# Low parts of the first two strips' transforms: a VectorE subtraction in place of a matmul and a ScalarE evacuation

**Profile.** How to read it: one execution, slowest core, us unless ns; L and a number is a source line. 1 busy time by engine, 2 the same in 40 slices (tenths; PEclk the granted TensorE clock), 3 DMA queues, 4 the chain that set the end, 5 groups by cost and what they waited for, 6 DMA issues and landing times.

```text
span 946.8 us, 10242 instructions; the slowest of 8 cores (939.5 to 946.8 us)
## 1 busy us (share of the span) xinstructions
PE 614.4 (65%) x3796; PEld 568.4 (60%) x3796; DVE 795.9 (84%) x846; ACT 420.8 (44%) x723; POOL 68.2 (7%) x83
## 2 busy tenths in 40 slices
PE   0000000000010499899999999999999999998996
PEld 0000000000010499899998999999999999998555
DVE  4887897888877617787899999999999999997887
ACT  0000000000010135656777778778678679675343
POOL 0000000000000000001022011110110110210001
PEclk9999999999999999999999999999999999999898
DMA  8999999999999322137499599797798897786367
GB/s 252 343 341 345 341 344 340 340 343 340 337 342 315 123 68 68 51 69 111 111 164 190 121 217 220 200 190 206 174 268 204 203 207 204 184 189 192 89 178 208
DMA packets 61493, 206.68 MB, mean 218 GB/s; under 512 B 27828, under 2 KB 29956, under 8 KB 41732
## 3 DMA queue, kind: packets, MB, share of 16 engines
q1 hardware_dynamic: 43348, 157.46, 49.5%
q0 software_dynamic: 18096, 48.57, 28.8%
HBM read 155.68 MB, written 25.17 MB: 191 GB/s over the span
## 4 chain that ended last, share of the span: by engine, by line
PE 46%; DMA 29%; DVE 17%; issue 5%; ACT 2%; SPq 1%; POOL 0%; DVEq 0%; ACTq 0%
DMA t_buf<-in_x_all 26%; PE ps L618 8%; DVE acc L1124 7%; PE ps L681 7%; PE ps L646 6%; PE ps L647 6%; PE ps L648 6%; DVE y L1050 5%; DMA acc<-tmp 3%; PE ps L713 2%; PE ps L631 2%; PE ps L714 2%; PE ps L717 2%; PE ps L715 2%; PE ps L716 2%
## 5 line engine op out<-in xcount | busy, mean ns | idle before, releaser
L1124 DVE SCALAR_TENSOR_TENSOR acc<-t_buf,taps,acc 128x2048 f32<-128x2048 f32 (+4 forms) x224 | 387.6, 1737 | 3.6
L618 PE MATMUL ps<-dft_s,xt 128*128 128x128 f32 x870 | 124.9, 281 | 248.4 <-DMA xt<-in_x_px 247.7
L1050 DVE BATCH_NORM_STATS2 y<-t_buf 128x6 f32<-128x512 f32 x384 | 236.9, 680 | 57.6 <-DMA t_buf<-in_x_all 57.1
L618 PEld LDWEIGHTS ps<-dft_s,xt 128*128 128x128 f32 x870 | 118.8, 196 | 254.7 <-DMA xt<-in_x_px 248.8
L774 ACT ACTIVATE bx_hi<-ps 128x384 fp32r<-128x384 f32 x145 | 71.9, 496 | 274.0 <-PE ps L618 270.3
L646 PE MATMUL ps<-wi_hi,bx_hi 128*128 128x384 f32 x435 | 160.0, 368 | 3.0 <-DVE tf L1103 1.6
L648 PE MATMUL ps<-wi_hi,bx_lo 128*128 128x384 f32 x435 | 147.9, 340 | 0.0
L647 PE MATMUL ps<-wi_lo,bx_hi 128*128 128x384 f32 x435 | 147.7, 340 | 0.0
L1103 DVE TENSOR_TENSOR tf<-ps,fil 128x384 f32<-128x384 f32 x145 | 80.0, 553 | 49.9 <-PE ps L648 48.2
L681 PE MATMUL ps<-dftt_s,tf 128*128 128x128 f32 (+1 forms) x816 | 106.4, 274 | 3.8 <-DVE tf L1103 3.8
L681 PEld LDWEIGHTS ps<-dftt_s,tf 128*128 128x128 f32 x816 | 103.1, 191 | 6.5 <-DVE tf L1103 6.4
(11 more groups left out here) (73 smaller groups left out, 592.5 us busy)
## 6 DMA issues: line engine op xcount, KB each, us to landing
t_buf<-in_x_all SPq DMA_DIRECT2D x94, 1024.0 KB, 15.9
xt<-in_x_px SPq DMA_DIRECT2D x72, 384.0 KB, 5.2
y<-in_x_own POOLq DMA_DIRECT2D x18, 1024.0 KB, 13.1
out<-y SPq DMA_DIRECT2D x18, 1024.0 KB, 7.5
tmp<-tmp POOLq DMA_DIRECT2D x12, 1024.0 KB, 9.1
acc<-tmp POOLq DMA_DIRECT2D x12, 1024.0 KB, 8.9
t_buf<-in_x_all SPq DMA_DIRECT2D x8, 256.0 KB, 16.1
y<-in_x_own POOLq DMA_DIRECT2D x3, 600.0 KB, 13.6
```

Of the source, the lines that this page charges most:

```text
L618: mm = nc.tensor.matmul(dft_bank(n)[:, k * P:(k + 1) * P], xt[:, u % XRING, q, k * P:(k + 1) * P], dft_s[:], start=(k == 0), stop=(k == KT ...
L1050: ins = nc.vector.bn_stats(bnst[:, at:at + 6], ring[:, n % RING, i * BN:(i + 1) * BN])
L1124: nc.vector.scalar_tensor_tensor(dst, src, weight, dst, ALU.mult, ALU.add).then_inc(tap[k], 1)
```

**Starting point.**

- time, median of 3 runs: 948.31 us (948.15 to 949.29)
- profiled execution: 948.57 us
- span of its slowest core: 946.8 us (cores: 939.5 to 946.8)
- VectorE (DVE) busy: 795.9 us, 84%
- TensorE (PE) busy: 614.4 us, 65%
- ScalarE (ACT) busy: 420.8 us, 44%

**Reference program.**

```python
def ref(x, fft_filter, w_in, w_dw, w_out):      # b=2, 384 channels, 256 x 256, P = 8
    t = jnp.einsum('bchw,oc->bohw', x, w_in)
    tp = t.reshape(b, hid, hb, P, wb, P)
    tf = jnp.fft.rfft2(tp, axes=(3, 5))
    tf = tf * fft_filter[None, :, None, :, None, :]
    t = jnp.fft.irfft2(tf, s=(P, P), axes=(3, 5)).reshape(b, hid, h, w)
    t = jax.lax.conv_general_dilated(t, w_dw, ..., feature_group_count=hid)   # 3 x 3, depthwise
    x1, x2 = t[:, :hid // 2], t[:, hid // 2:]
    g = jax.nn.gelu(x1, approximate=False) * x2
    return jnp.einsum('bchw,oc->bohw', g, w_out)

x = x + ref(group_norm(x), fft_filter, w_in, w_dw, w_out)    # 32 groups
```

**Modification.**

`LOW_BY_VECTOR` holds pairs 3 to 37. For these TensorE issues no `rest`, and ScalarE no `evacuate_rest`. VectorE instead reads the transform's bank, subtracts the high part and writes `bx_lo`, right behind the filter product of the pair three earlier. Pairs 0 to 2 and 38 to 144 are as before.

```diff
+LOW_BY_VECTOR = range(AHEAD, 2 * STRIP_PAIRS + NPAIR)
+
+def rests_before(n):
+
+    return n - len(range(LOW_BY_VECTOR.start, min(max(n, LOW_BY_VECTOR.start), LOW_BY_VECTOR.stop)))
...
             def rest(n):
 
-                if n >= PAIRS:
+                if n >= PAIRS or n in LOW_BY_VECTOR:
                     return
...
             def evacuate_rest(n):
 
-                if n >= PAIRS:
-                    return
-                act.wait_ge(rest_done, n + 1)
+                if n >= PAIRS or n in LOW_BY_VECTOR:
+                    return
+                act.wait_ge(rest_done, rests_before(n) + 1)
+                if n == LOW_BY_VECTOR.stop:
+
+                    act.wait_ge(lo_ready, n)
                 nc.scalar.activation(bx_lo[:, n % BXRING], dft_bank(n), ACT.Identity).then_inc(lo_ready, 1)
...
                 nc.vector.tensor_tensor(tf[:, n % TFRING], mix_bank(n), fil[:], ALU.mult).then_inc(tf_ready, 1)
+                low_part(n + AHEAD)
+
+            def low_part(n):
+
+                if n not in LOW_BY_VECTOR:
+                    return
+                dve.wait_ge(bx_ready, n + 1)
+                if n == LOW_BY_VECTOR.start:
+
+                    dve.wait_ge(lo_ready, n)
+
+                wait(dve, a_done, n - BXRING + 1)
+                nc.vector.tensor_tensor(bx_lo[:, n % BXRING], dft_bank(n), bx_hi[:, n % BXRING].bitcast(F32),
+                                        ALU.subtract).then_inc(lo_ready, 1)
```

**Estimate beforehand.** TensorE was taken to set the pace from about 335 to 460 us, VectorE from 360 us after the change; 120 us become about 114 to 115, less 2 to 3 us taken back, a 3 us gain: 945.3 us, range 940.5 to 950.0.

**Outcome.** The edit hardly moved the run time (-0.38%).

| | before | after |
|---|---|---|
| time, median of 6 runs | 948.80 us (947.59 to 950.39) | 945.02 us (943.94 to 945.80) |
| span of the profiled execution's slowest core | 946.8 us | 944.0 us |
| TensorE, VectorE, ScalarE busy | 614.4, 795.9, 420.8 us | 609.2, 811.3, 403.9 us |

The ratio is 0.9962, with a 95% interval of 0.9952 to 0.9973: 3.8 us less. Measured again in a later series, the ratio was 0.9974 (0.9961 to 0.9986), about 2.5 us less; the medians there were 946.42 and 948.55 us. Medians here count every run, while ratios and mean spans leave out the few slow ones, in which the cores of one die ran longer at a lower granted clock.

A forecast was written before the change was run, and what follows sets the result against it.

The forecast's parts named there:

- the sum: From 340 to 460 us, taking the busier of TensorE and VectorE per stretch, the 120 us become about 114 to 115.
- what was taken back for friction: 2 to 3 us off the gain, because VectorE's long tap operations and TensorE's banks wait for each other.
- The saving on TensorE: 35 matmuls of 334 ns leave TensorE in the two strips, 11.7 us.
- TensorE could do 20 us in 18.1: About 5.8 pairs fall in each 20 us stretch; without their matmuls TensorE needs 18.1 us for it.
- The load on VectorE: 35 added subtractions, each priced like the filter product at 554 ns: 19.4 us, 3.2 us more per 20 us stretch.
- VectorE took over as the limit: From 360 us on VectorE's 13.8 to 16.9 us per stretch become 17.0 to 20.1; a stretch keeps nothing to 2 us.
- The strongest way to the other side: Waits for ScalarE stay, 19.4 us meets some 15 us of room, second strip lengthens: near 951 us; chance of slower 0.22.

**Why the prediction came out right, and which of its sums did not hold.**

The prediction was 945.3 us, a gain of 3 us, and 945.02 us were measured, 3.8 us less than before (about 2.5 us in a second measurement). The direction holds, and so does the argument that the change pays where TensorE sets the pace and VectorE has room. The figure itself came out by luck: three steps of the sum were wrong, and with what was taken back for friction they cancelled.

**Main cause: the first strip gets shorter, the second does not.** From the filter product of pair 0 to that of pair 21 the kernel took 69.7 us and takes 67.1 (median of the cores), from pair 21 to pair 37 it took 57.3 us and takes 57.3. Inside the first strip, from pair 3 to pair 20, it took 58.55 us and takes 55.70, the same on every core to 0.1 us. From pair 37 to pair 105, where nothing was changed, it took 265.6 and takes 265.5 us, so the gain is carried on. The 2.6 us are also the gain in the mean span of the cores (943.1 before; 940.3 and 940.8 us in the two sets of the changed kernel). With the subtraction in the first strip alone the ratio was the same 0.9974 as with both strips on the same chip; in the second strip alone the kernel took 949.59 us where it had 948.37. That TensorE sets the pace here, with VectorE's idle time as the room, was the argument of the prediction; it holds for the first strip.

**The saving on TensorE was mis-sized: 11.7 us forecast, about 6 real.** The prediction multiplied the 35 matmuls by their duration of 334 ns. Matmuls overlap: from the start of the removed matmul to the start of the next one it was 331.43 to 331.61 us, 0.18 us (median of all 0.17), and 35 of them are 6.0 to 6.3 us. With the matmuls out, ScalarE's 35 copies left in and no subtraction on VectorE the kernel took 942.34 us, 6.0 us less than before, so the gain is the matmuls' and not ScalarE's. "TensorE could do 20 us in 18.1" should have read about 19.

**The load on VectorE was rightly named, and its unit was a little too large.** The forecast was 554 ns for each. VectorE starts its next operation 0.47 us after the subtraction began, as here in the second strip of the changed kernel (core 3; start us, duration, what):

```profile
412.75 0.55 DVE L1114 TENSOR_TENSOR tf<-ps,fil 128x384 f32<-128x384 f32 x1
413.21 0.55 DVE L1127 TENSOR_TENSOR bx_lo<-ps,bx_hi 128x384 fp32r<-128x384 f32 x1
413.68 2.84 DVE L1149 SCALAR_TENSOR_TENSOR acc<-t_buf,taps,acc 128x1200 f32<-128x1200 f32 x2
416.43 0.55 DVE L1114 TENSOR_TENSOR tf<-ps,fil 128x384 f32<-128x384 f32 x1
416.90 0.55 DVE L1127 TENSOR_TENSOR bx_lo<-ps,bx_hi 128x384 fp32r<-128x384 f32 x1
417.37 2.97 DVE L1149 SCALAR_TENSOR_TENSOR acc<-t_buf,taps,acc 128x1200 f32<-128x1200 f32 x2
420.25 0.55 DVE L1114 TENSOR_TENSOR tf<-ps,fil 128x384 f32<-128x384 f32 x1
```

VectorE does not idle between them: a pair takes what its operations take, 3.68 and 3.82 us here. The kernel before had short waits for the mixing at this place:

```profile
414.29 0.55 DVE L1103 TENSOR_TENSOR tf<-ps,fil 128x384 f32<-128x384 f32 x1
414.75 2.84 DVE L1124 SCALAR_TENSOR_TENSOR acc<-t_buf,taps,acc 128x1200 f32<-128x1200 f32 x2
418.20 0.56 DVE L1103 TENSOR_TENSOR tf<-ps,fil 128x384 f32<-128x384 f32 x1 [0.61 <-PE ps L648]
418.68 2.96 DVE L1124 SCALAR_TENSOR_TENSOR acc<-t_buf,taps,acc 128x1200 f32<-128x1200 f32 x2
421.60 0.56 DVE L1103 TENSOR_TENSOR tf<-ps,fil 128x384 f32<-128x384 f32 x1
```

Its pairs took 3.91 and 3.40 us. So in the second strip VectorE took over as the limit. The forecast had it do so from 360 us on, and in the first strip, which ends at about 393 us, that did not come. Single pairs there do get one subtraction longer (pair 11 to 12: 3.36 us before, 3.82 after), but the strip makes it up where VectorE had waited for ScalarE's GELU (pair 18 to 19: 8.41 us before, 6.00 after).

The second strip shows the take-over in TensorE's waits too. Its waits for the filter product ahead of the transform back, from 395 to 454 us before and 392 to 452 us after on core 3 (engine, what it waited for, us in total, times, longest), first before:

```profile
PE ps L681 <- DVE tf L1103: 1.3, 1, 1.3
```

and after:

```profile
PE ps L689 <- DVE tf L1114: 4.2, 3, 1.6
```

**What the load costs.** With the matmuls out and no subtraction the second strip took 55.1 us; with the subtraction it is back at 57.3. There TensorE's saving (14 matmuls of the 35 at 0.17 us are 2.4 us, of which 2.2 arrive) is paid back in full. In the first strip the load costs next to nothing: from pair 3 to pair 20, with 17 subtractions on VectorE, the kernel takes 55.70 us, and 55.62 with the matmuls out and no subtraction.

**The strongest way to the other side did not come.** It had the second strip getting longer because VectorE's waits for ScalarE would not shrink. They did shrink: on core 3, from 330 to 475 us, the two waits for the GELU were 6.0 and 4.8 us before,

```profile
DVE acc L1140 <- ACT tmp L910: 6.0, 1, 6.0
DVE acc L1140 <- ACT t_buf L910: 4.8, 1, 4.8
```

and in the changed kernel

```profile
DVE acc L1165 <- ACT tmp L921: 3.2, 1, 3.2
DVE acc L1165 <- ACT t_buf L921: 2.8, 1, 2.8
```

The two waits were 4.8 us shorter in all, and the new work went into that time. The second of them lies in the second strip. There VectorE's waits of 9.7 us (4.9 for the mixing, 4.8 for the GELU) became 3.8 us, while 14 subtractions of 0.47 us, 6.6 us, came in: the room was about used up, and the strip kept its length.

**Why the sum came out.** The forecast cut the time from 340 to 460 us into six stretches of 20 us and took for each the larger of TensorE's and VectorE's forecast busy time, 114.2 us for the 120. That rule drops the time in which neither engine works all the way through. The kernel before comes to 116.0 us by the same rule (20.0 + 20.0 + 17.5 + 20.0 + 20.0 + 18.5), so about 4 us of the 5.8 us that the sum gave were such gaps, and not the change. Taking back 2 to 3 us for friction undid most of that. The two prices, 0.334 us for a matmul in place of 0.17 and 0.554 for a subtraction in place of 0.47, erred to opposite sides. With the measured prices and 5.8 pairs to a stretch the same rule gives 112.9 us against 116.0, an estimate of 3.1 us: 2.5 from 340 to 400 us and 0.6 from 400 to 460. Compared like with like, the method comes close to the measured 2.6 us and puts them in the right strip.

**Left open.** The slowest core gained 3.8 us in one measurement and about 2.5 in another; the two intervals overlap. The slowest core also carries what happens long after the change: in the changed kernel's profile the two longest cores (943.1 and 944.0 us) have a mean granted clock of 0.989, the three shortest (937.2 to 939.2 us) 0.997, and on every core the clock is below full only after pair 105. The subtraction in the second strip alone made the kernel 1.2 us slower; 0.46 of it is the added subtraction between pairs 20 and 21, and the rest stays open.

**What to carry to other kernels.**

Price an instruction that is taken out of a back-to-back stream by the distance to the start of the next one, not by its duration: here 0.17 to 0.18 us against 0.334 on TensorE, and 0.47 against 0.55 on VectorE. Moving work from one engine to another pays only stage by stage, as far as the receiving engine idles in that very stage: the same edit gave 2.6 us in the strip where VectorE had 15, 3 and 6 of 20 us free one after the other, nothing in the next strip, and for all pairs it cost 0.435 us for each pair further on. The 3 to 4% of VectorE's time that was idle there was next to no room for more work. When a stage is summed by the busier engine of each stretch, sum the kernel before by the same rule; otherwise gaps that stay count as gain.

**What the runs showed of the hardware.**

With the subtraction for all pairs the granted TensorE clock sank in stretches where it had been full. Core 3, kernel before, then with all pairs (columns as in the stretches above):

```profile
500.00:600.00 100.00, 97.92 (x648) 93.96 (x647) 96.16 (x65) 78.11 (x129) 16.56 (x17) 1.00 0.88 191
600.00:700.00 100.00, 99.89 (x646) 95.07 (x645) 97.57 (x63) 76.27 (x123) 13.08 (x16) 1.00 0.84 204
```

```profile
500.00:600.00 100.00, 86.67 (x545) 81.72 (x544) 97.44 (x82) 57.96 (x90) 16.84 (x15) 0.96 0.83 175
600.00:700.00 100.00, 92.98 (x581) 87.56 (x580) 96.96 (x81) 61.46 (x91) 9.07 (x14) 0.95 0.68 170
```

TensorE was busy 87 to 93 us in 100 where it had been busy 98 to 100, and a granted clock of 0.95 to 0.96 of 2.4 GHz means that it spent part of the time at the lower of its two levels, 1.2 GHz. From pair 37 to pair 105 the eight cores spent 17 to 31 of some 295 us there, and in the kernel before none did. What that cost was not measured apart. The 0.435 us for each pair are no more than the subtraction's own 0.47 us, so VectorE's load alone is enough to account for the slowdown.
